# Value products of attention B: six of 512 columns per half in place of 24 of 128

**Profile.** One profiled execution on the slowest core, in us unless ns is written; L12 is line 12 of the kernel. 1 busy time (PEld: TensorE's weight loads), 2 busy tenths in 40 slices (PEclk: granted clock), 3 DMA queues, 4 the chain that ended last, 5 costly groups with the idle time before them and its releaser, 6 DMA issues.

```text
span 211.0 us, 5460 instructions; the slowest of 8 cores (209.8 to 211.0 us)
## 1 busy us (share of the span) xinstructions
PE 178.4 (85%) x2264; PEld 137.7 (65%) x2264; DVE 153.3 (73%) x353; ACT 95.5 (45%) x159; POOL 77.3 (37%) x94
## 2 busy tenths in 40 slices
PE   0548397876797999899999979999998999988984
PEld 0447375643584766688776768667776867767974
DVE  6689899697986876887889787666694134566781
ACT  3131225002654355558346445853555776755330
POOL 8379608459261387027155200230020230015200
PEclk9999859699999999999999999999999999999999
DMA  5974792300592200940320192000000010000001
GB/s 115 293 217 90 182 252 63 87 3 3 120 189 79 74 4 3 225 86 4 101 53 3 32 224 52 3 4 2 3 0 5 6 28 3 0 3 0 0 28 50
DMA packets 18312, 14.19 MB, mean 67 GB/s; under 512 B 5984, under 2 KB 14624, under 8 KB 18288
## 3 DMA queue, kind: packets, MB, share of 16 engines
q1 hardware_dynamic: 17728, 12.80, 25.6%
q10 hardware_dynamic: 432, 0.79, 1.3%
q0 software_dynamic: 128, 0.26, 0.4%
HBM read 3.68 MB, written 0.52 MB: 20 GB/s over the span
## 4 chain that ended last, share of the span: by engine, by line
PE 56%; DVE 21%; ACT 8%; POOL 5%; issue 4%; DMA 3%; SPq 1%; DVEq 0%; ACTq 0%; POOLq 0%
PE ps L380 16%; PE psm L380 12%; PE pse L380 12%; PE psv L380 10%; DVE R L966 5%; ACT PT L1389 3%; DMA qsB<-pB 3%; PE ps L477 2%; SPq L330 1%; ACT OT L1400 1%; POOL tc_ L266 1%; PE ps L555 1%; POOL pB L271 1%; DVE rt L1054 1%; DVE tc_ L937 1%
## 5 line engine op out<-in xcount | busy, mean ns | idle before, releaser
L966 DVE TRANSPOSE_TENSOR_REDUCE R<-psm 128x32 f32<-128x1024 f32 x42 | 52.3, 1246 | 16.2 <-PE psm L380 15.9
L1389 ACT ACTIVATE PT<-pse 128x1024 f32<-128x1024 f32 x42 | 43.0, 1024 | 27.9 <-PE pse L380 27.9
L380 PE MATMUL psm<-qsB,ks 63*128 63x512 f32 (+1 forms) x144 | 23.0, 426 | 1.6 <-DVE R L966 1.6
L380 PE MATMUL pse<-qsB,ks 64*128 64x512 f32 (+1 forms) x144 | 23.2, 427 | 0.0
L349 POOL TENSOR_TENSOR hT<-th,cbs 128x512 f32<-128x512 f32 x6 | 7.7, 1281 | 33.2 <-ACT cbs L1449 29.0
L380 PE MATMUL pse<-identb,maskb 64*128 64x256 bf16 x128 | 12.8, 278 | 4.9 <-ACT PT L1389 2.5
L1400 ACT ACTIVATE OT<-psv 128x512 f32<-128x512 f32 x16 | 9.6, 597 | 16.0 <-PE psv L380 16.0
L380 PEld LDWEIGHTS psm<-qsB,ks 63*128 63x128 f32 (+1 forms) x144 | 12.3, 188 | 4.5 <-DVE R L966 2.5
L380 PE MATMUL ps<-xs,wqx 128*128 128x256 f32 x72 | 12.6, 321 | 2.8 <-DVE wqx L1155 2.8
L380 PE MATMUL psm<-identb,maskb 64*128 64x256 bf16 x128 | 12.7, 278 | 2.2 <-DVE R L966 2.0
L380 PEld LDWEIGHTS ps<-xs,wqx 128*128 128x128 f32 x72 | 10.6, 217 | 4.6 <-DVE xs L909 3.0
(11 more groups left out here) (257 smaller groups left out, 411.0 us busy)
## 6 DMA issues: line engine op xcount, KB each, us to landing
qsB<-pB SPq DMA_DIRECT2D x21, 256.0 KB, 5.2
qsA<-pA SPq DMA_DIRECT2D x22, 64.0 KB, 2.0
ksA<-pA SPq DMA_DIRECT2D x22, 64.0 KB, 2.0
qsB<-pB ACTq DMA_DIRECT2D x3, 256.0 KB, 4.2
tables<-in_tables SPq DMA_DIRECT2D x1, 640.0 KB, 9.7
hT<-in_folds SPq DMA_DIRECT2D x1, 576.0 KB, 8.0
xs<-in_x SPq DMA_DIRECT2D x2, 256.0 KB, 6.4
out<-zz SPq DMA_DIRECT2D x4, 128.0 KB, 1.8
```

The costliest lines, as they stand in the source:

```text
L380: return e.matmul(o, l, r, start=start, stop=stop, skip_group_check=True)
L966: e.tensor_reduce(red, max_bank(b, u)[:].rearrange("p i (c q) -> p (i c) q", q=32), AX.X, ALU.max, apply_transpose=True).then_inc(s_mr, 1)
L1389: e.activation(PT[g % 4], exp_bank(b, u)[:], ACT.Exp, scale=(8.0 ** -0.5, 0.125)[br]).then_inc(s_pt, 1)
```

**Old kernel.**

| what | value |
|---|---|
| median of 3 runs | 213.02 us (212.68 to 213.88) |
| the profiled execution's own time | 212.78 us |
| its span, slowest core | 211.0 us (all cores: 209.8 to 211.0) |
| TensorE matmul busy | 178.4 us, 85% |
| VectorE busy | 153.3 us, 73% |
| ScalarE busy | 95.5 us, 45% |
| GpSimd busy | 77.3 us, 37% |
| chain that ended last | TensorE 56%, VectorE 21%, ScalarE 8%, GpSimd 5% |
| mean granted TensorE clock, by core | 0.951 to 0.976 |

**Reference program.**

```python
x = L0_attn_x                                   # (32, 256, 128) float32
xn = _layernorm(x)
x = x + attention_A(xn, ...) + ffn(xn, ...)     # ffn holds attention B and a mixture of experts

# attention B, 16 heads, inside ffn
ckv = x @ Wkva                                  # latent (16) and rope key (32), shared by all heads
kv_latent, k_rope = ckv[:, :, :16], ckv[:, :, 16:]
kv = (kv_latent @ Wkvb).reshape(b, t, H, 32).transpose(0, 2, 1, 3)
...
att = jnp.einsum('bhqd,bhkd->bhqk', q, k) / sqrt(64)
att = jax.nn.softmax(jnp.where(causal, att, -inf), axis=-1)
y = jnp.einsum('bhqk,bhkd->bhqd', att, v)       # v is kv, padded with zeros
return y.transpose(0, 2, 1, 3).reshape(b, t, H * D) @ Wo
```

**Patch.** In attention B a product takes four heads of a unit at once, 512 columns of `PT`, since all heads share the stationary operand. The column group no longer stands for the head within four: group 2a + qt holds the four heads a of query tile qt. `pv_half` waits for each unit's exponentials just ahead of its products, in both branches. The transposes of `norm` read contiguous columns of `OT`, VectorE's view of the result and the order of the folded matrix in set-up are permuted to match.

```diff
             def pv_half(br, b, hh):
                 n = 4 * b + 2 * br + hh
-                w.wait_ge(s_pt, 3 * n + 3)
                 released(w, ("v", "k2")[br], b)
                 w.wait_ge(s_sa, 2)
                 if n:
                     w.wait_ge(s_ot, n)
+                begun = set()
                 for u in range(3 * hh, 3 * hh + 3):
                     kt, qt, h0 = UNITS[u]
+                    P = PT[unit(br, b, u) % 4]
+                    w.wait_ge(s_pt, unit(br, b, u) + 1)
+                    if br == 1:
+                        for a in range(2):
+                            r = 32 * (2 * a + qt)
+                            t = mm(PV[r:r + 17, :], vB[b % 3][:, kt, :], P[:, a, :], qt not in begun, True)
+                        begun.add(qt)
+                        continue
                     for i in range(8):
                         a, j = divmod(i, 4)
-                        v = vA[b % 3][:, kt, h0 + i, :] if br == 0 else vB[b % 3][:, kt, :]
                         c = 256 * a + 128 * qt
-                        t = mm(PV[32 * j:32 * j + (9, 17)[br], c:c + 128], v,
-                               PT[unit(br, b, u) % 4][:, a, 128 * j:128 * j + 128], u == 3 * hh and a == 0, True)
+                        t = mm(PV[32 * j:32 * j + 9, c:c + 128], vA[b % 3][:, kt, h0 + i, :], P[:, a, 128 * j:128 * j + 128], u == 3 * hh and a == 0, True)
                 t.then_inc(s_pv, 1)
...
# norm, TensorE
-                        t = e.transpose(bk[:, c:c + 128], OT[n % 2][:, 256 * a + 128 * qt:256 * a + 128 * qt + 128], ident)
+                        o = c if br else 256 * a + 128 * qt
+                        t = e.transpose(bk[:, c:c + 128], OT[n % 2][:, o:o + 128], ident)
...
# setup_wvo, TensorE
-                    t = mm(bk[:, 64 * g:64 * g + 64], raw3[:, g, :], raw2[:, g, :], g == 0, g == 3)
+                    hh, a = divmod(g, 2)
+                    o = bk[:, 128 * hh:128 * hh + 128].rearrange("p (j a r) -> p a j r", j=4, a=2)[:, a]
+                    t = mm(o, raw3[:, g, :], raw2[:, g, :].rearrange("p (j r) -> p j r", j=4), g == 0, g == 3)
...
# norm, VectorE
-                v = bk[:].rearrange("p (q h r) -> p q h r", q=2, h=8)
+                v = bk[:].rearrange("p (h q r) -> p q h r" if br else "p (q h r) -> p q h r", q=2, h=8)
```

**Predicted.** TensorE was taken to set the pace in the attention stage. About 2.2 us for longer blocks, less about 0.5 us at the last block and perhaps 0.3 us in gaps, gave +1.4 us: 214.4 us, range 212.4 to 216.3.

**After the run.** The kernel now needs 1.4% more time.

The changed kernel takes 216.4 us (median of 3 runs, 215.76 to 235.8 us) against 213.02 us before: a ratio of 1.014, 95% interval 1.0086 to 1.0194. Ratios in this document leave out runs in which four or more cores were granted a clearly lower clock, here the run of 235.8 us with four cores at 0.80 to 0.90. The change makes the kernel slower by a little over one per cent.

A forecast was written before the change was run, and what follows sets the result against it.

The forecast's parts named there:

- the even form was already limited by streaming: Attention B's value products before the change: four groups streaming 107 ns a pass give 26.7 ns per start; fewer, longer products save nothing.
- the rival: Attention B's blocks: 26 ns is issuing pace, a long pass costs 213 ns; block 1.02 us, kernel 209.8 us; chance of faster 0.15.
- uneven groups add 0.43 us at most, some 0.3 us: Each attention B block: two groups stream 1.71 us instead of 1.28 us, so it grows 0.43 us at most, some 0.3 us.
- The allowance for time lost at the edges of the even form: Attention B's blocks: the even form lost time at its edges, so growth is some 0.3 us, not 0.43 us.
- The 2.2 us that the prediction put down for six or seven blocks: Attention B's value products: six or seven longer blocks on the path cost about 2.2 us together.
- six or seven blocks lie on the path: Attention B's eight value-product blocks: nearly every one lies on the path; six or seven were counted at their added length.
- gaps absorb another 0.3 us: TensorE's work in the attention stage: gaps in it absorb perhaps 0.3 us of the added time.
- the last block would end 0.5 us earlier: Attention B's last block: waiting unit by unit leaves 0.85 + 0.17 us behind the last exponential, not 1.55 us, saving about 0.5 us.

The follow-up runs named there:

- the second measurement: The changed kernel, unaltered, measured again beside the follow-up runs: 215.92 us against 213.63 us for the kernel before, ratio 1.0118 (1.0082 to 1.0154).

**Why the prediction was right in direction and too small in size.**

The main cause: the new assignment of column groups gives two of the four groups twice the work of the other two, and a block of attention B's value products grows from 1.50 to 1.91 us, nearly always on the path. With the four groups made even again, at 256 columns a product, the block took 1.49 us and the kernel 212.95 us, 0.9964 of the time before (0.9919 to 1.0008); with the uneven groups kept but the products cut back to 128 columns, the block took 1.94 us and the kernel 215.69 us. The changed kernel takes 216.4 us (1.014, 1.0086 to 1.0194), and 215.92 us beside those two.

The forecast was 214.4 us, with a range of 212.4 to 216.3 us. The direction was right; the measured 216.4 us lies 0.1 us above the range, the second measurement of 215.92 us within it. In the steps below a pass is one of the two TensorE records that each float32 product leaves.

- **That the even form was already limited by streaming: right.** The prediction divided a block's 1.50 us among its 48 passes and read the 26 ns between two starts as four groups that each stream 128 columns in 107 ns. The starts are not 26 ns apart: they come in fours. One block of the kernel before, cut into stretches (stretch, its length, busy us and number of passes of TensorE, then of its weight loads, of VectorE and of ScalarE, granted clock, DMA; passes still running are counted again):

```profile
148.25:148.28 0.03, 0.03 (x4) 0.03 (x7) 0.00 (x0) 0.00 (x0) 1.00 0.00 0
148.28:148.36 0.08, 0.08 (x4) 0.08 (x8) 0.00 (x0) 0.00 (x0) 1.00 0.00 0
148.36:148.39 0.03, 0.03 (x7) 0.03 (x8) 0.00 (x0) 0.00 (x0) 1.00 0.00 0
```

Four passes start within 0.03 us, none in the next 0.08 us, then more: twelve rounds, (1.50 - 0.27) / 11 = 0.11 us apart, which is what one group takes to stream a pass. So the reading of the average was right, and the rival, that the starts themselves set the pace and a pass of 512 columns costs 213 ns, is out twice over: in the changed kernel passes of 512 columns start 0.43 us apart in a group, and halving the number of passes at equal columns changed the block only from 1.50 to 1.49 us. The Trainium skill, TensorEngine Tiling (Array Packing), Key Properties, says that different tiles can load weights and multiply in parallel; the trace agrees, with four passes and eight weight loads in the first 0.45 us of a block.

- **That uneven groups add 0.43 us at most, some 0.3 us: the upper figure was the right one.** Four rounds of 0.43 us show in the trace. Every block on the path passed on 0.39 to 0.42 us. The allowance for time lost at the edges of the even form had no ground: both forms lose about the same there, 1.43 us in the chain for 12 x 107 ns = 1.28 us of streaming, and 1.84 us for 4 x 427 ns = 1.71 us. The 2.2 us that the prediction put down for six or seven blocks is also slightly more than its own 0.3 us gives (at most 2.1 us).
- **That six or seven blocks lie on the path: right.** Of the first seven, six pass on their full 0.4 us; only the third is absorbed, since TensorE used to wait 0.33 us for VectorE's maxima behind it. Leaving out a third of the products shortened each block by 0.86 us and the kernel by 5.7 us.
- **That gaps absorb another 0.3 us: wrong.** The one absorbed block had been counted out already, and no other gap took anything.
- **That the last block would end 0.5 us earlier: this step failed most.** It was to gain because its products no longer stand as a whole behind the last exponentials. But TensorE has six products of the experts to do in that time, and the timeline of before, at the last block, shows how little it truly waited (idle time in brackets):

```profile
183.15 1.03 ACT L1389 ACTIVATE PT<-psm 128x1024 f32<-128x1024 f32 x1 [0.20 <-PE psm L380]
...
184.23 1.51 PE L380 MATMUL psv<-PT,vB 128*17 128x128 f32 x48 [0.23 <-ACT PT L1389]
```

And after the change:

```profile
185.33 1.02 ACT L1398 ACTIVATE PT<-psm 128x1024 f32<-128x1024 f32 x1 [0.20 <-PE psm L380]
...
186.11 1.91 PE L380 MATMUL psv<-PT,vB 128*17 128x512 f32 x12
```

The block can start only 0.24 us before the exponentials end (186.35 us), so 1.72 us still stand between their end and the copy at 188.07 us, where the prediction had 1.02 us. The chain of the kernel before printed 1.04 us of exponentials ahead of the block, the timeline 0.23 us of idle TensorE. Only the latter, and the tail of the products before it, can be won: starting by units saved 0.28 us, measured by putting the wait for all three units back (3.07 us from the last scores to the copy, against 2.79 us). The block's own 0.4 us took more than that, and from the last scores on, the last block ends 0.11 us later than before, not 0.5 us earlier.

The sum as measured on core 3: six blocks 2.40 us, the last block 0.39 us, less 0.29 us for the wait by units, 2.50 us in all (2.44 to 2.50 us over the eight cores), where the prediction had +1.4 us. Of the miss of 1.1 us, 0.6 us is the last block, 0.3 us the gaps, 0.2 us the size of the blocks; all three point the same way, and no error hid another. The medians, 213.02 and 216.4 us, differ by 3.4 us, those of the second comparison by 2.3 us; the interval of the first ratio, 1.8 to 4.1 us, holds the 2.5 us. In the profiled executions the slowest core's span grew by 3.0 us: 2.46 us in the blocks, 0.39 us because its first block starts later (78.72 against 78.33 us), and 0.15 us behind the last one. On the eight cores that first block starts anywhere from 77.00 to 78.33 us before the change and from 77.03 to 78.72 us after it, so the remainder is within what differs from core to core, and no part of it was traced to the change.

**What to carry to other kernels.**

When small products run side by side in column groups, count the columns that each group streams: here the block lasted as long as its fullest group, and fewer, longer instructions were worth nothing, as the groups already streamed without gaps. Of several ways to merge products, take the one that deals the work out evenly; here 12 products of 256 columns cost the same as 24 of 128, and six of 512 cost 0.4 us more per block because six products cannot be dealt evenly to four groups. And where a chain shows a long wait on another engine, look up the idle time of the waiting engine before booking the wait as a gain: here it was 0.23 us of 1.04 us.

**What the runs showed of the hardware.**

Each float32 product of these blocks appears as two passes. The first passes of four different groups start together, within 0.03 us, although the kernel issues both passes of a product with one call: the second pass of a group starts when its own group is free (0.43 us later at 512 columns), and the other groups do not wait for it. In what order the passes stand in the instruction stream is not shown. The pattern held at 128, 256 and 512 columns (blocks of 1.50 and 1.49 us, and 1.05 us with one product of 512 columns per group).

A pass took 273 ns at 128 columns, 379 ns at 256 and 592 ns at 512. That is 0.83 ns a column, two cycles at the full clock of 2.4 GHz, and a fixed part of some 166 ns that overlaps with the next pass; the profile models the ends of passes, so the fixed part is less certain than the 0.83 ns, which the distance between starts in a group confirms (0.43 us for 512 columns).

The Trainium skill, TensorEngine Tiling (Array Packing), Instruction Overhead, gives each matmul an overhead of about 60 cycles. In these blocks no such cost adds up: four passes start within 0.03 us, and 24 passes fewer left the block 0.01 us shorter. As a floor for a very short product it was not tried here.
